# One fp32 product per block for token rows and router logits, logits summed by VectorE, and another order for the last chunk

**Profile.** One profiled execution on the slowest core, in us unless ns is written; L12 is line 12 of the kernel. 1 busy time (PEld: TensorE's weight loads), 2 busy tenths in 40 slices (PEclk: granted clock), 3 DMA queues, 4 the chain that ended last, 5 costly groups with the idle time before them and its releaser, 6 DMA issues.

```text
span 191.9 us, 4673 instructions
## 1 busy us (share of the span) xinstructions
PE 176.7 (92%) x1258; PEld 156.0 (81%) x1258; DVE 121.9 (63%) x492; ACT 116.0 (60%) x252; POOL 125.6 (65%) x143
## 2 busy tenths in 40 slices
PE   6799999999998479999999999999999999999950
PEld 6466889999987448788889989999999888898840
DVE  5656998777696369875655656556555564655540
ACT  3668788887751046647566666665766665667430
POOL 6604356788875686877776747764457787778675
PEclk9879999999999978999999999999999999999997
DMA  5999940111111453425745885655323546543110
GB/s 188 305 400 387 376 155 30 46 45 46 43 45 52 103 136 74 142 99 152 185 129 166 239 160 152 173 151 143 112 60 95 141 113 194 163 126 111 54 42 29
DMA packets 22408, 26.69 MB, mean 139 GB/s; under 512 B 4064, under 2 KB 16996, under 8 KB 22384
## 3 DMA queue, kind: packets, MB, share of 16 engines
q1 hardware_dynamic: 18032, 17.72, 33.0%
q0 software_dynamic: 4064, 8.60, 13.2%
q10 hardware_dynamic: 288, 0.07, 0.2%
HBM read 16.16 MB, written 11.41 MB: 144 GB/s over the span
## 4 chain that ended last, share of the span: by engine, by line
PE 55%; POOL 18%; DVE 9%; issue 8%; DMA 5%; ACT 3%; SPq 0%; DVEq 0%
PE ps_y L461 14%; POOL zsa L1075 8%; PE ps_gu L443 8%; PE ps_gu L433 8%; PE ps_gu L438 8%; PE ps_h L451 7%; POOL out L1097 7%; PE ps_z L422 4%; PE ps_gu L362 3%; POOL rh L1067 3%; DMA out<-zt 2%; DVE wall L698 2%; DVE bn L656 2%; DMA xt<-x_rows 2%; DMA zt<-zsb 1%
## 5 line engine op out<-in xcount | busy, mean ns | idle before, releaser
L1084 POOL DMA_INDIRECT zsb<-zt x38 | 37.0, 973 | 20.3 <-issue 9.5
L1097 POOL DMA_INDIRECT out<-zt x38 | 36.9, 972 | 14.4 <-issue 10.4
L598 ACT ACTIVATE sg<-ps_gu,zt 128x256 f32<-128x256 f32 x76 | 36.1, 475 | 16.1 <-PE ps_gu L443 12.2
L914 DVE TENSOR_TENSOR hh<-ps_gu,sg 128x512 f32<-128x512 f32 x38 | 26.3, 692 | 28.6 <-ACT sg L598 27.6
L461 PEld LDWEIGHTS ps_y<-wall,hT 128*128 128x128 f32 x304 | 39.5, 191 | 4.8 <-issue 2.0
L461 PE MATMUL ps_y<-wall,hT 128*128 x304 | 40.3, 275 | 1.5 <-ACT hT L605 1.5
L1075 POOL DMA_INDIRECT zsa<-zr x32 | 31.8, 994 | 13.1 <-issue 7.9
L433 PE MATMUL ps_gu<-wall,z_hi 128*128 x76 | 33.8, 445 | 2.5 <-ACT z_hi L592 2.5
L922 DVE SCALAR_TENSOR_TENSOR zt<-ps_y,zt 128x128 f32<-128x128 f32 x76 | 23.2, 347 | 16.0 <-PE ps_y L461 16.0
L362 PE MATMUL ps_gu<-pad,ckw 128*128 128x128 f32 x256 | 31.7, 276 | 0.2 <-ACT pad L559 0.2
L362 PEld LDWEIGHTS ps_gu<-pad,ckw 128*128 128x128 f32 x256 | 29.9, 191 | 2.0 <-issue 0.9
(11 more groups left out here) (158 smaller groups left out, 218.5 us busy)
## 6 DMA issues: line engine op xcount, KB each, us to landing
zt<-zsb SPq DMA_DIRECT2D x38, 131.0 KB
zt<-zsa SPq DMA_DIRECT2D x38, 67.0 KB
xt<-x_rows SPq DMA_DIRECT2D x8, 256.0 KB, 7.9
ew<-gate_up_w SPq DMA_DIRECT2D x8, 256.0 KB, 7.4
xp<-x_pairs SPq DMA_DIRECT2D x8, 256.0 KB, 8.7
zsb<-nulls SPq DMA_DIRECT2D x8, 131.0 KB, 7.0
ckw<-conv_k SPq DMA_DIRECT2D x2, 512.0 KB, 7.7
wall<-down_w SPq DMA_DIRECT2D x1, 1024.0 KB, 11.8
```

Of the source, the lines that this page charges most:

```text
L598: nc.scalar.activation(sg[u % 2][:, s, :], ps_gu[u % 2][:, s * N:s * N + H], ACT.Silu, scale=zt[:, u % RING, s, RSTD:RSTD + 1]).then_inc(s ...
L914: nc.vector.tensor_tensor(hh[u % 2][:], ps_gu[u % 2].rearrange("p (s c) -> p s c", s=2)[:, :, H:2 * H], sg[u % 2][:], ALU.mult).then_inc(h ...
L1084: nc.gpsimd.indirect_dma_start(zsb, bass.IndirectOffsetOnAxis(row[:, SLOT_B:SLOT_B + 1].bitcast(U32), 0), row, None, bounds_check=last_row ...
L1097: nc.gpsimd.indirect_dma_start(out, bass.IndirectOffsetOnAxis(row[:, TOKEN:TOKEN + 1].bitcast(U32), 0), row[:, ACC:ACC + P], None, bounds_ ...
```

**Timings so far.**

| what | value |
|---|---|
| time, median of 3 | 194.17 us (193.9 to 194.81) |
| profiled execution | 193.63 us, span 191.9 us |
| mean granted TensorE clock | 0.975 |
| busy in the span: PE / DVE / ACT / POOL | 176.7 / 121.9 / 116.0 / 125.6 us |
| chain that ended last, by engine | PE 55%, POOL 18%, DVE 9%, issue 8%, DMA 5%, ACT 3% |
| PE busy and clock in 60 to 65, 65 to 70, 70 to 75 us | 3.38 us at 1.00, 2.46 us at 0.98, 5.00 us at 0.68 |

**Reference program.**

```python
x = x + relu(conv(ln_c(x), conv_kernel, groups=8) + bias)
t = x.reshape(16, 256, 128)
flat = ln_t(t).reshape(-1, 128)
logits = flat @ router_w.T                      # 8 experts
vals, idx = top_k(logits, 2); w = softmax(vals)
dense_w = zeros(s, 8).at[arange(s)[:, None], idx].add(w)
g = einsum('sd,edh->esh', flat, w_gate)         # h = 256
u = einsum('sd,edh->esh', flat, w_up)
y = einsum('esh,ehd->esd', silu(g) * u, w_down)
out = t + einsum('esd,se->sd', y, dense_w)
```

**Modification.** A tile `mix` holds, for each group of 32 channels and each of the four token corners, a block of the identity (32 columns) beside the router's 8 columns. One fp32 product of 160 columns per channel group now gives rows and the group's share of the logits, in both banks of `ps_gu1`; VectorE sums the four shares (`sum_logits`) into `logits` in SBUF, from which it takes the top two. ScalarE copies the rows only after that sum. `rank` takes the waits for its bank that the logits had. In the last round of the convolution stage VectorE takes the statistics of chunk 6 and the weights of chunk 5 ahead of chunk 6's top two. ScalarE copies the rows of chunk 6 ahead of `weigh` of chunk 5, and copies the rows of chunk 7 and splits the first unit's tile ahead of `weigh` of chunk 6. VectorE sums chunk 7's logits and splits the first unit's tile ahead of the gap and the slots of chunk 6; TensorE transposes that tile ahead of `rank`, and one of the two dummy products behind it is gone.

```diff
@@ -91,7 +91,7 @@
 
         ckw = sb("ckw", [P, QUADS * BANDS, P])
         rwt = sb("rwt", [P, E])
-        rwp = sb("rwp", [P, QUADS, 4, E])
+        mix = sb("mix", [P, QUADS, 4, QC + E])
         ew = sb("ew", [P, E, 2 * H])
         wall = sb("wall", [P, E * WROW], F32R)
         wall3 = wall[:].rearrange("p (e c) -> p e c", e=E)
@@ -106,6 +106,7 @@
         rstd1, nmr1 = sb("rstd1", [P, CHUNKS * TT]), sb("nmr1", [P, CHUNKS * TT])
         rh = sb("rh", [P, CHUNKS * TT])
 
+        logits = sb("logits", [P, BT, E])
         top = sb("top", [P, BT, E])
         top_id = sb("top_id", [P, BT, E], U32)
         cab = sb("cab", [P, BT, 2])
@@ -156,9 +157,8 @@
         ps_c = [ps_t[0], ps_t[1], ps_h[:], ps_y1[:]] * 2
         ps_route = [(ps_h[:], ps_y1[:])[(b - LAST - 1) % 2] for b in range(len(BATCHES))]
 
-        def logits_of(b):
-            cols = (BATCHES[b][1] - BATCHES[b][0]) * TT * E
-            return ps_route[b][:, 0:cols].rearrange("p (t e) -> p t e", e=E)
+        mixed = ps_gu1[:].rearrange("p (g x) -> p g x", g=QUADS)[:, :, 0:4 * (QC + E)].rearrange(
+            "p g (t j) -> p t j g", t=4)
 
         def ranks_of(b):
             cols = ((BATCHES[b][1] - BATCHES[b][0]) * TT + 1) * 2 * E
@@ -179,7 +179,8 @@
             sem("upper_made"), sem("upper_ready"), sem("tri_made"), sem("iod_ready"))
         ids_ready, bias_step, bias_ready, pick_made, pick_ready = (
             sem("ids_ready"), sem("bias_step"), sem("bias_ready"), sem("pick_made"), sem("pick_ready"))
-        rwc_ready, rwp_zeroed, rwp_ready = sem("rwc_ready"), sem("rwp_zeroed"), sem("rwp_ready")
+        rwc_ready, mix_zeroed, mix_ident, rwp_ready = (
+            sem("rwc_ready"), sem("mix_zeroed"), sem("mix_ident"), sem("rwp_ready"))
         centred, w_hi_ready, w_lo_ready = sem("centred"), sem("w_hi_ready"), sem("w_lo_ready")
 
         bn1_ready, ve1_ready, rstd1_made, rstd1_ready = (
@@ -187,7 +188,7 @@
         xn_ready, xnT_ready = sem("xn_ready"), sem("xnT_ready")
         padded_act, padded_dve = sem("padded_act"), sem("padded_dve")
         conv_ready, t_ready = sem("conv_ready"), sem("t_ready")
-        t_rows_ready, logits_ready, t_copied = sem("t_rows_ready"), sem("logits_ready"), sem("t_copied")
+        mixed_ready, logits_summed, t_copied = sem("mixed_ready"), sem("logits_summed"), sem("t_copied")
         bn2_ready, ve2_ready, rh_ready, rstd_written = (
             sem("bn2_ready"), sem("ve2_ready"), sem("rh_ready"), sem("rstd_written"))
         top_made, gap_made, ids_found, cab_ready, mask_ready, rank_ready = (
@@ -367,30 +368,26 @@
                     last.then_inc(conv_ready, 1)
 
             def rows_and_logits(n):
-                b = BATCH_OF[n]
                 pe.wait_ge(t_ready, CH * n + 2)
-                if n >= 2:
-                    pe.wait_ge(t_copied, n - 1)
+                if n == 0:
+                    pe.wait_ge(w_lo_ready, 6)
+                    pe.wait_ge(rwp_ready, 4)
+                    pe.wait_ge(mix_ident, 1)
                 else:
-                    pe.wait_ge(w_lo_ready, n + 5)
-                rows = ps_t[n % 2].rearrange("p (t g c) -> p t g c", t=4, g=QUADS)
+                    pe.wait_ge(t_copied, n)
+                    pe.wait_ge(logits_summed, n)
                 for g in range(QUADS):
-                    last = nc.tensor.transpose(rows[:, :, g, :], xq(n, g), ident[:])
-                last.then_inc(t_rows_ready, 1)
-                if n == BATCHES[b][0]:
-                    if b < 2:
-                        pe.wait_ge(w_lo_ready, 7 + b)
-                    else:
-                        pe.wait_ge(slots_ready, b - 1)
-                at = (n - BATCHES[b][0]) * TT * E
-                for g in range(QUADS):
-                    last = nc.tensor.matmul(ps_route[b][:, at:at + TT * E], xq(n, g),
-                                            rwp[:, g].rearrange("p t e -> p (t e)"), start=g == 0, stop=g == QUADS - 1)
-                last.then_inc(logits_ready, 1)
+                    last = nc.tensor.matmul(ps_gu1[:, g * 2 * P:g * 2 * P + 4 * (QC + E)], xq(n, g),
+                                            mix[:, g].rearrange("p t j -> p (t j)"), start=True, stop=True)
+                last.then_inc(mixed_ready, 1)
 
             def rank(b):
                 held = (BATCHES[b][1] - BATCHES[b][0]) * TT
                 pe.wait_ge(mask_ready, b + 1)
+                if b < 2:
+                    pe.wait_ge(w_lo_ready, 7 + b)
+                else:
+                    pe.wait_ge(slots_ready, b - 1)
                 dst = ranks_of(b)
                 nc.tensor.matmul(dst, upper[:], mask[:, BT - held:BT + 1, :], start=True, stop=False)
                 for t in range(held):
@@ -499,12 +496,12 @@
 
             keep_warm(ps_y0, 1)
             rows_and_logits(CHUNKS - 1)
-            rank(LAST - 1)
             pe.wait_ge(w_lo_ready, E)
             pe.wait_ge(down_loaded, 16)
             pe.wait_ge(table_ready, 1)
             transpose_z(0)
-            keep_warm(ps_y0, 2)
+            rank(LAST - 1)
+            keep_warm(ps_y0, 1)
             at = {0: [expert_of(0, 0), expert_of(0, 1)]}
             for u in range(UNITS + 2):
                 if u < UNITS:
@@ -512,6 +509,7 @@
                         pe.wait_ge(t_ready, CH * CHUNKS)
                     if u == 1:
                         pe.wait_ge(t_copied, CHUNKS)
+                        pe.wait_ge(logits_summed, CHUNKS)
                     gate_up(u, 0, at[u])
                 if u == 2:
                     rank(LAST)
@@ -560,9 +558,9 @@
                                    ps_x[n % 2][rows, :].rearrange(banded, q=QUADS * IMG, j=PR)).then_inc(padded_act, 1)
 
             def copy_rows(n):
-                act.wait_ge(t_rows_ready, n + 1)
-                nc.scalar.copy(zr[:, n * TT:(n + 1) * TT, 0:P], ps_t[n % 2].rearrange("p (t c) -> p t c", c=P)
-                               ).then_inc(t_copied, 1)
+                act.wait_ge(logits_summed, n + 1)
+                nc.scalar.copy(zr[:, n * TT:(n + 1) * TT, 0:P].rearrange("p t (g c) -> p t g c", g=QUADS),
+                               mixed[:, :, 0:QC, :].rearrange("p t c g -> p t g c")).then_inc(t_copied, 1)
 
             def weigh(b):
                 c0, c1 = BATCHES[b]
@@ -580,9 +578,9 @@
 
             def router_blocks():
                 act.wait_ge(rwc_ready, 1)
-                act.wait_ge(rwp_zeroed, 1)
+                act.wait_ge(mix_zeroed, 1)
                 for t, (rows, _, _) in enumerate(corners):
-                    nc.scalar.copy(rwp[rows, :, t, :], ps_rw[rows, :].rearrange("p (g e) -> p g e", g=QUADS)
+                    nc.scalar.copy(mix[rows, :, t, QC:QC + E], ps_rw[rows, :].rearrange("p (g e) -> p g e", g=QUADS)
                                    ).then_inc(rwp_ready, 1)
 
             def z_heads(u):
@@ -616,12 +614,14 @@
             weight_heads(0)
             weight_heads(1)
             for n in range(CHUNKS):
-                if n >= 2:
+                if 2 <= n < CHUNKS - 1:
                     weigh(n - 2)
                 if n + 1 < CHUNKS:
                     fill_pad(n + 1, 0, 2)
                 if n >= 1:
                     copy_rows(n - 1)
+                if n == CHUNKS - 1:
+                    weigh(n - 2)
                 if n + 1 < CHUNKS:
                     fill_pad(n + 1, 2, 4)
                 if n == 0:
@@ -632,9 +632,9 @@
                 if n == 0:
                     for e in range(6, E):
                         weight_heads(e)
-            weigh(LAST - 1)
             copy_rows(CHUNKS - 1)
             z_heads(0)
+            weigh(LAST - 1)
             for u in range(UNITS + 2):
                 if u < UNITS:
                     silu(u, 0)
@@ -720,10 +720,13 @@
                 nc.vector.tensor_scalar(ve2[:, i], bn2[:, i, 2], 4.0 / P, 4.0 * EPS_FFN, ALU.mult, ALU.add
                                         ).then_inc(ve2_ready, 1)
 
+            def sum_logits(b):
+                dve.wait_ge(mixed_ready, b + 1)
+                nc.vector.tensor_reduce(logits[:], mixed[:, :, QC:QC + E, :], AX.X, ALU.add).then_inc(logits_summed, 1)
+
             def top_two(b):
                 c = (BATCHES[b][1] - BATCHES[b][0]) * TT
-                logits = logits_of(b)
-                dve.wait_ge(logits_ready, BATCHES[b][1])
+                dve.wait_ge(logits_summed, b + 1)
                 for t in range(c):
                     last = nc.vector.max(top[:, t, :], logits[:, t, :])
                 last.then_inc(top_made, 1)
@@ -923,7 +926,7 @@
                                                           row[:, w:w + 1], row[:, held:held + P], ALU.mult, ALU.add)
                 last.then_inc(y_ready, 1)
 
-            nc.vector.memset(rwp[:], 0.0).then_inc(rwp_zeroed, 1)
+            nc.vector.memset(mix[:], 0.0).then_inc(mix_zeroed, 1)
             for b in range(2):
                 nc.vector.memset(pad[b][:], 0.0).then_inc(pads_zeroed, 1)
             nc.vector.memset(mask[:, BT, :], 0.0)
@@ -951,6 +954,9 @@
```

(24 more changed lines are left out.)

**After the run.** The edit cost 0.59% of the run time.

The changed kernel took 194.90 us (median of 20, 193.83 to 196.84), the kernel before beside it 193.87 us (193.11 to 194.89): a ratio of 1.0059, 95% interval 1.0038 to 1.0080. It is 0.59% slower, about 1.1 us. Its profiled execution took 194.78 us, its span is 192.8 us.

A forecast was written before the change was run, and what follows sets the result against it. The prediction took ScalarE's pads and GpSimd's scatter to bound the convolution stage, TensorE the expert stage. Gain 1.9 less cost 0.8 gave 1.1 us sooner, with 0.2 counted for the clock: 192.9 us, range 191.2 to 194.8.

The forecast's parts named there:

- TensorE is not the limit in the convolution stage: Convolution stage: period tied to ScalarE's pads and GpSimd's scatter; the product saves TensorE 0.35 us a chunk, worth nothing in time.
- ScalarE's wait for GpSimd's rh: End of the last chunk: ScalarE's 5.08 us idle ahead of the last copy goes, so first z_hi starts 1.9 us sooner.
- the sum fits into VectorE's gaps: Every chunk: VectorE's sum of the logit shares, 0.22 to 0.3 us a chunk, fits in its gaps.
- the late copies cost about 0.8 us net: First chunk: copy 1.3 us later, about 0.8 reaching GpSimd's scatter chain; chunk 6: about 1.2 us, partly covered by statistics going first.
- The case that the prediction named as strongest against it: Both late copies reach the last chunk in full (1.3 + 1.2 us), z_hi starts later: 195.3 us; slower had chance 0.18.
- the end moves with the start of the first unit: Expert stage: from 68.58 us bound by TensorE almost without a gap, so an earlier first unit means an earlier end.
- The clock: TensorE, 70 to 75 us: low clock of 0.68 may shrink with the shorter wait, worth up to 1.6 us, 0.2 counted.

**Why the prediction was wrong.**

- **That TensorE is not the limit in the convolution stage: right, but the saving was overrated.** From the first pass of a chunk's rows and logits to TensorE's next instruction the kernel before took 1.25 us in the first chunk and 1.29 us in a middle one, the changed kernel 1.09 and 1.17 us. The single product saves 0.12 to 0.16 us a chunk; the forecast was 0.35. It was counted as nothing in the time, and nothing of it was seen there.
- **That ScalarE's wait for GpSimd's rh (the factor of the second layer norm) ahead of the last copy goes away: right, and worth more than forecast.** With the new order of the last chunk alone the kernel took 191.41 us beside 194.19, a ratio of 0.9873. ScalarE's first z_hi (its part of the first expert unit's tiles, for which TensorE waits), forecast 1.9 us sooner by this term, came 3.16 us sooner, counted from VectorE's first residual in each trace, as are all differences of this kind below.
- **That the sum fits into VectorE's gaps: wrong.** It took 0.29 us as estimated. But ScalarE's copy waits for it. In the trace the copy waited 0.45 us in a chunk in the middle, 1.39 us in the first and 1.39 us in chunk 5, whose sum stands behind VectorE's early ends (its count for the first table), and TensorE's convolution 3.4 us in all for ScalarE's pads, where it had waited 0.2 us. The Trainium skill, page "PSUM — Partial Sum Buffer", section "PSUM bank collisions raise a hardware error", says that two engines may not use one PSUM bank on the same partitions at once, reads against reads included. The changed kernel's two readers of `ps_gu1` are ordered, the sum first, in every chunk; no run here shows what a collision does.
- **That the late copies cost about 0.8 us net: far too small, and by another path.** The first scatter came 1.0 us later, near the forecast, and GpSimd's chain of scatters was 1.40 us late at chunk 4's first. But that chain is not unbroken: in the kernel before GpSimd stood idle for 3.00 us ahead of chunk 5's first scatter, waiting for VectorE, in the changed kernel for 3.33, and with the new order alone for 1.39. What arrives there comes through the pads, the convolution and the copies. The late copy of chunk 5 was counted as partly covered by the new order of the last chunk, and it was not: chunk 5's first scatter ran at 65.28 us in the changed kernel and at 61.65 with the order alone, which is 3.32 us, and the first z_hi came 2.55 us later. The case that the prediction named as strongest against it, that both late copies arrive in full (2.5 us), is what the first z_hi shows; its start was still sooner than before, because the order had gained 3.16 us and not 1.9. Moving VectorE's sum forward in just the first chunk and chunk 5 gave back 1.16 us of the 3.32 and 0.46% of the time (ratio 1.0013 instead of 1.0059); letting ScalarE copy ahead of the sum gave back 1.19 us and 0.56% (1.0003).
- **What was missing from the sum: the rows are ready only with the whole product.** Before, the copy could start after four transposes, 0.60 to 0.66 us by their records; now it takes all eight passes, 1.25 to 1.35 us. With the new order of the last chunk and the four logit products put ahead of the four transposes, without the single product, the rows came 0.9 us later and chunk 5's scatter 1.27 us later than with the order alone. The single product delays the rows by 0.6 to 0.7 us, so the figure is rather too large for this term. If the terms add up, 0.9 us or more of the 3.32 is left for the sum's own time and its other waits; that is argued, not measured. That chunks now share one pair of banks, where before every second chunk had its own, does not show: TensorE never waited for them to come free.
- **That the end moves with the start of the first unit: the step that failed.** The changed kernel's first z_hi came 0.67 us sooner (67.29 instead of 67.96; I had forecast 1.1) and its end 1.1 us later. A second chain ends at unit 7: GpSimd's first scatter of chunk 5, then 8.43 to 8.45 us of scatters and rh in every one of the eight kernels, then, where GpSimd is the one waited for, 1.14 to 1.21 us to chunk 7's gap on VectorE and 1.42 us to base_i (the count that the second table is made from), then about 9 us to the second table, then unit 7's load. TensorE's own rows show where the lead went. At the transpose of unit 3 (75.23 us, before 75.80) the changed kernel was still 0.57 us ahead. At its step behind VectorE's product of unit 1, which had stood behind VectorE's 1.10 us wait for rh of chunk 7, it was 0.08 us behind; ahead of unit 7 it was 0.62 us behind through waits for VectorE; and the wait for unit 7's load (0.37 us by its row) made that 1.15 us, since the kernel before did not wait there. Every kernel with the single product waited 0.37 to 0.57 us for this load, none without it did. The kernel with the copy ahead of the sum is the plainest case: its first z_hi lay 2.05 us sooner than before, its chunk 5 scatter 0.52 us later, and its time was that of the kernel before (1.0003).
- **The clock: right in direction, but no gain was seen from it.** The granted clock was 0.68 in the mean from 70 to 75 us before (0.50, the level of 1.2 GHz, from 70 to 73 us, after TensorE had been idle for 2.54 us until 68.58) and 1.00, 2.4 GHz, in the changed kernel, where that idle time was 0.74 us. TensorE was busy 4.50 of these 5 us, but 23.16 us went from the first z_hi to that of unit 7, against 21.29 before: behind its first product TensorE waited 2.0 us for ScalarE, VectorE and the load, against 0.2 us before, counting the waits of 0.2 us and more in its rows.

**The main cause of the measured outcome.** The change has two parts of opposite sign. The new order of the last chunk alone makes the kernel 1.27% faster. The single product with VectorE's sum alone makes it 1.55% slower (197.03 us beside 194.19), and 1.86% on top of the new order. It makes the token rows of every chunk wait for the whole product and then for VectorE, which delays ScalarE's pads, the convolution, the copies behind it and so GpSimd's scatters of the last chunks; the second table and unit 7's load follow these at a nearly fixed distance. Net 0.59% slower. That the single product is the loss is shown by the two runs with one part each. The copy's wait for VectorE's sum is shown with 0.46 to 0.56%; how the remaining 1.3% divide between the late rows and the sum itself is seen in the traces (1.27 and about 0.9 us of chunk 5's scatter, the second by subtraction) but not resolved in the times.

**What to carry to other kernels.**

Joining two products to save instructions also joins their readiness and their bank: whoever needed only the first now waits for both. Where two engines then read the bank in turn, look at which stands first and where in its list: here the copy waited 0.45 us behind the sum in a middle chunk and 1.39 us where VectorE's list was busy. Before a gain at a hand-over is counted, follow every chain that meets the stage behind it, not only the one that ended last: with the copy put ahead of the sum, unit 0 started 2.05 us sooner than in the kernel before and unit 7 no sooner, since its load followed another chain. A change with two parts is worth timing in parts: here one was worth 1.27%, and the other took it away.

**What the runs showed of the hardware.**

That the mean granted clock from 70 to 75 us rose from 0.68 to 1.00 while the kernel became slower had not been expected: in the first units TensorE then waited 0.3 to 0.5 us at a time for ScalarE and VectorE, and for a load. With the order alone, at the same clock of 1.00 and with 0.8 us of such waits, the way from the first z_hi to that of unit 7 took 21.87 us. The load of unit 7, two tiles of 67 KB each, was on the chain with 3.00 us from the second issue to TensorE's transpose in the changed kernel, and 3.20 us with the copy ahead of the sum. In the kernel with the order alone and in the one with the copy ahead of the sum TensorE waited 0.67 us for a single unit's load (at 113.60 and 161.10 us); such lone waits are of the size of the differences between the nearer variants.
